# A Flamingo block on one core: where the first batch's stacks are loaded, the end of the preparation, and small parts of the projection work inside attention

### What does this kernel compute?

```python
x = x + tanh(g_xattn) * attention(layernorm(x), ctx)   # 16 heads of 16, B=4, 512 queries, 1024 keys
x = x + tanh(g_ffn)   * moe(layernorm(x))

def attention(query, key_value):                       # query 4x512x256, key_value 4x1024x192
    q = (query @ Wq + bq)...; k = (key_value @ Wk + bk)...; v = (key_value @ Wv + bv)...
    attn = softmax(clip(q k^T * 16**-0.5, -CLAMP, CLAMP))
    return (attn @ v) @ Wo + bo

def moe(h):                                            # normed = rms-normalised h, 2048 tokens
    shared = relu(normed @ sw1 + sb1) @ sw2 + sb2
    probs = sigmoid(normed @ router_w.T); top 2 of 8 experts, weights normalised
    return shared + sum of the two experts' relu(normed @ ew1 + eb1) @ ew2 + eb2, weighted
```

### Which lines change?

Three things are altered. The second half of the first batch's stacks (pairs 4 to 7) is loaded behind the last row store, and the first half's 16 loads go one behind each row store instead of three. The last batch's first V tile stands ahead of its two Q tiles; the check's sum on TensorE comes behind V tile 2 instead of 1, and two rounds of row statistics on VectorE stand at other places. In attention, each WO is issued in four parts and each TN in two, at steps 2, 3, 5, 6; 9, 10, 12, 13; 19, 20; 21, 22, and the logits and the places at 25 and 29 (before: 2, 9, 17, 20, 24, 28). VectorE's norm moves from step 13 to step 16.

```diff
@@ -400,15 +400,15 @@
             if n < B - 1:
                 PREP += [(n, K, i) for i in range(4)] + [(n, V, i) for i in range(4)] + [(n, TX, 0), (n, TX, 1)]
             else:
-                PREP += [(n, K, 0), (n, K, 1), (n, TX, 0), (n, TX, 1), (n, K, 2), (n, K, 3), (n, Q, 0), (n, Q, 1),
-                         (n, V, 0), (n, V, 1), (n, V, 2), (n, V, 3)]
+                PREP += [(n, K, 0), (n, K, 1), (n, TX, 0), (n, TX, 1), (n, K, 2), (n, K, 3),
+                         (n, V, 0), (n, Q, 0), (n, Q, 1), (n, V, 1), (n, V, 2), (n, V, 3)]
         FILLS = len(PREP)
-        STATS_AT = ((0, K, 0), (1, TC, 2), (1, V, 0), (2, K, 2))
+        STATS_AT = ((0, K, 0), (1, TC, 2), (2, TC, 0), (2, V, 0))
         FIRST_NORM = (0, K, 2)
         STAGED = [(n, kind, j) for n, kind, j in PREP if kind in (Q, K)]
         STAGES = len(STAGED)
         BY_ACT = (TX, TC, Q, K)
-        CHECK_1, CHECK_2, SQUARE_W = (B - 1, Q, 0), (B - 1, V, 0), 3
+        CHECK_1, CHECK_2, SQUARE_W = (B - 1, Q, 0), (B - 1, V, 1), 3
         SUMS = B + 2 + STAGES - KD
 
         def act_alone(f):
@@ -449,8 +449,10 @@
         POST = ((WO, 0), (WO, 1), (TN, 0), (TN, 1), (LOGITS, 0), (PLACES, 0))
         NORM_BEFORE = POST.index((TN, 0))
         WS = GROUPS * KT
-        POST_AT = [2, 9, 17, 20, 24, 28]
-        NORM_AT = 13
+        POST_PARTS = (4, 4, 2, 2, 1, 1)
+        PARTS_AT = ((2, 3, 5, 6), (9, 10, 12, 13), (19, 20), (21, 22), (25,), (29,))
+        POST_AT = [steps[-1] for steps in PARTS_AT]
+        NORM_AT = 16
 
 
 
@@ -500,6 +502,10 @@
         def post_slot(b, s):
 
             return POST_AT.index(s) if b > 0 and s in POST_AT else None
+
+        def part_slot(b, s):
+
+            return next(((i, steps.index(s)) for i, steps in enumerate(PARTS_AT) if b > 0 and s in steps), None)
 
         def after(n, kind, t):
 
@@ -604,7 +610,7 @@
 
 
             written = STAGED.index((0, Q, KD - 1)) + 1
-            first = stack_loads(0, 0, stack_in[0]) + stack_loads(0, 1, stack_in[1])
+            first = stack_loads(0, 0, stack_in[0])
             for s in range(STAGES):
                 write_rows(s)
                 if s == written + 1:
@@ -614,10 +620,9 @@
                     sp.wait_ge(wo_split, 1)
                     for i in range(DEEP):
                         sp.wait_ge(stage_out[i], outs(i, written))
-                if s > written:
-                    for _ in range(min(3, len(first))):
-                        load(*first.pop(0))
-            for one_load in first:
+                if s > written and first:
+                    load(*first.pop(0))
+            for one_load in first + stack_loads(0, 1, stack_in[1]):
                 load(*one_load)
             for i in range(DEEP):
                 sp.wait_ge(stage_out[i], outs(i, STAGES))
@@ -1834,22 +1839,30 @@
                             last = mm(dst[:, u * D:(u + 1) * D], c, w, start=(i == 0), stop=(i == 4))
                 last.then_inc(fill_done, 1)
 
+            WO_TERMS = [(a, b, k) for k in range(KD) for a, b in PASSES]
+
             def post(n, i):
+                for part in range(POST_PARTS[i]):
+                    post_part(n, i, part)
+
+            def post_part(n, i, part):
                 kind, t = POST[i]
-                dst = bank()
+                dst = mb_bank(fill[0]) if part else bank()
                 if kind == WO:
-                    pe.wait_ge(on_split, KD * (n + 1))
-                    for u in range(2):
-                        cols = slice((2 * t + u) * P, (2 * t + u + 1) * P)
-                        last = product(dst[:, u * D:(u + 1) * D], lambda a, k: on_p[a][:, k, cols],
-                                       lambda a, k: wo_p[a][:, k, :])
+                    if part == 0:
+                        pe.wait_ge(on_split, KD * (n + 1))
+                    u, first_half = part // 2, part % 2 == 0
+                    cols = slice((2 * t + u) * P, (2 * t + u + 1) * P)
+                    for a, b, k in WO_TERMS[0:3] if first_half else WO_TERMS[3:6]:
+                        last = mm(dst[:, u * D:(u + 1) * D], on_p[a][:, k, cols], wo_p[b][:, k, :],
+                                  start=(a, b, k) == WO_TERMS[0], stop=(a, b, k) == WO_TERMS[-1])
                 elif kind == TN:
-                    pe.wait_ge(normed_done, n + 1)
-                    for u in range(2):
-                        for k in range(KD):
-                            at = (u * KD + k) * P
-                            last = nc.tensor.transpose(dst[:, at:at + P],
-                                                       normed[:, n * QT + 2 * t + u, k * P:(k + 1) * P], ident[:, :])
+                    if part == 0:
+                        pe.wait_ge(normed_done, n + 1)
+                    for k in range(KD):
+                        at = (part * KD + k) * P
+                        last = nc.tensor.transpose(dst[:, at:at + P],
+                                                   normed[:, n * QT + 2 * t + part, k * P:(k + 1) * P], ident[:, :])
                 elif kind == PLACES:
                     pe.wait_ge(masks_done, n + 1)
                     m = mask_s[:, :, :].rearrange("p t e -> p (t e)")
@@ -1862,7 +1875,8 @@
                             cols = slice(BLK * j, BLK * (j + 1))
                             last = mm(dst[BLK * j:BLK * j + E, 0:QT * BLK].rearrange("e (t c) -> e t c", c=BLK),
                                       rw_t[:, k, :], n_t[:, :, k, cols], start=(k == 0), stop=(k == KD - 1))
-                last.then_inc(post_done, 1)
+                if part == POST_PARTS[i] - 1:
+                    last.then_inc(post_done, 1)
 
             def score(dst, i, a, g, kt):
 
@@ -1923,7 +1937,7 @@
                 if PREP[f] == (B - 1, V, 3):
                     pe.wait_ge(checks_done, 2)
                 prep(f)
-                if PREP[f] == (B - 1, V, 1):
+                if PREP[f] == (B - 1, V, 2):
                     pe.wait_ge(consts_set, 1)
                     pe.wait_ge(wo_split, 1)
                     pe.wait_ge(checks_done, 1)
@@ -1956,8 +1970,8 @@
                         if w + 2 < B * WS:
                             scores(w + 2)
                         values(w, prob_3)
-                        if (i := post_slot(b, s)) is not None:
-                            post(b - 1, i)
+                        if (at := part_slot(b, s)) is not None:
+                            post_part(b - 1, *at)
                         if w == B * WS - 3:
                             turn_x(0)
```

### What did one profiled run look like?

The page is one execution under the profiler, slowest core; times in us unless marked ns, Lnnn a source line. Parts: engine busy times, 40 slices in busy tenths (PEclk is TensorE's granted clock), DMA queues, the critical chain, the costliest instruction groups (busy, mean ns, idle before and its releaser), DMA issues.

```text
span 663.7 us, 13079 instructions
## 1 busy us (share of the span) xinstructions
PE 633.3 (95%) x4709; PEld 451.1 (68%) x4709; DVE 412.0 (62%) x760; ACT 526.2 (79%) x866; POOL 152.0 (23%) x183
## 2 busy tenths in 40 slices
PE   5999999999999999899999799999999999999995
PEld 4888522233332333333689799999999999999995
DVE  5998402033341335145788567888787888888785
ACT  3777799999997999899554278687989979887860
POOL 5664500003022102110421300232222212224100
PEclk9999999999997999999999799999999999999999
DMA  8999708392988284830101686777878787785184
GB/s 263 320 329 352 280 2 111 51 121 34 221 211 144 42 104 65 142 128 1 57 17 45 220 256 197 247 239 249 259 232 281 247 274 248 242 270 177 46 261 140
DMA packets 75203, 118.24 MB, mean 178 GB/s; under 512 B 11172, under 2 KB 55928, under 8 KB 73976
## 3 DMA queue, kind: packets, MB, share of 16 engines
q1 hardware_dynamic: 66912, 102.38, 56.3%
q0 software_dynamic: 4416, 13.13, 6.8%
q10 hardware_dynamic: 3800, 1.79, 1.1%
HBM read 85.75 MB, written 31.52 MB: 177 GB/s over the span
## 4 chain that ended last, share of the span: by engine, by line
PE 66%; ACT 12%; DVE 11%; issue 6%; DMA 4%; SPq 1%; another core or an unknown queue 0%; ACTq 0%; DVEq 0%
PE pv L1905 19%; PE sc L1870 14%; PE sc L1776 11%; PE sc L2034 6%; PE pv L2034 5%; ACT w_p L1032 3%; DVE w_p L1489 3%; ACT h_f L1078 3%; ACT h_p L1081 3%; PE sc L1834 2%; DMA b_sb<-in_L_ffn_eb 2%; DVE h_p L1620 2%; PE mb L1776 1%; PE sc L1828 1%; ACT w_p L1038 1%
## 5 line engine op out<-in xcount | busy, mean ns | idle before, releaser
L1048 ACT ACTIVATE prob<-sc 128x1024 f32<-128x1024 f32 x172 | 169.8, 1191 | 8.4 <-PE sc L1870 6.2
L1078 ACT ACTIVATE h_f<-sc,b_sb 128x256 f32<-128x256 f32 (+1 forms) x232 | 94.3, 484 | 76.4 <-issue 30.7
L1776 PE MATMUL sc<-xt_p,w_p 128*128 128x256 f32 x1104 | 140.8, 284 | 2.6 <-DVE xt_p L1137 1.3
L1776 PEld LDWEIGHTS sc<-xt_p,w_p 128*128 128x128 f32 x1104 | 133.6, 190 | 5.4 <-DVE xt_p L1137 4.0
L1870 PEld LDWEIGHTS sc<-q_stack,k_stack 48*128 48x128 f32 x512 | 45.6, 186 | 116.5 <-ACT prob L1048 59.7
L1870 PE MATMUL sc<-q_stack,k_stack 48*128 48x512 f32 x512 | 108.3, 479 | 3.9 <-ACT clip L1048 2.7
L914 POOL DMA_INDIRECT y_tok<-y_sb,y_row x36 | 57.0, 1583 | 203.4 <-DVE y_sb L1640 198.9
L1081 ACT ACTIVATE h_p<-sc,b_sb 128x256 fp32r<-128x256 f32 (+1 forms) x232 | 95.6, 501 | 0.0
L1620 DVE TENSOR_TENSOR h_p<-h_f,h_p 128x512 fp32r<-128x512 f32 x104 | 70.5, 686 | 40.3 <-ACT h_p L1081 38.9
L1048 ACT ACTIVATE clip<-sc 128x1024 f32<-128x1024 f32 x84 | 88.3, 1191 | 5.4 <-PE sc L1870 5.4
L1905 PE MATMUL pv<-prob,v 128*17 128x512 f32 x688 | 91.2, 603 | 0.3 <-DVE o_q L1446 0.2
(11 more groups left out here) (273 smaller groups left out, 658.7 us busy)
## 6 DMA issues: line engine op xcount, KB each, us to landing
w_raw<-in_L_ffn_ew SPq DMA_DIRECT2D x42, 1024.0 KB
k_stack<-k_rows SPq DMA_DIRECT2D x36, 256.0 KB, 10.9
k_rows<-stage_p SPq DMA_DIRECT2D x24, 256.0 KB, 4.5
q_stack<-q_rows SPq DMA_DIRECT2D x36, 128.0 KB, 11.7
y_tok<-zero_t POOLq DMA_DIRECT2D x8, 512.0 KB, 21.4
w_raw<-in_L_ffn_sw SPq DMA_DIRECT2D x4, 1024.0 KB
y_all<-y_tok SPq DMA_DIRECT2D x8, 512.0 KB, 7.9
x_in<-slot_x SPq DMA_DIRECT2D x15, 257.0 KB, 2.8
```

The costliest lines, as they stand in the source:

```text
L1048: nc.scalar.activation(prob_3[w % 3][u % 2][:, :, :], sc[u % 3][:, :, :], ACT.Exp, scale=SCALE).then_inc(exp_done, 1)
L1078: last = nc.scalar.activation(copy[:, m % len(ms), :], src[:, m % len(ms), :], ACT.Relu, bias=b1_sb[s % 3][:, m:m + 1])
L1776: last = mm(dst, lhs(a, k), rhs(b, k), start=(i == 0), stop=(i == len(todo) - 1))
```

### What were the times without the change?

| | before |
|---|---|
| median of 3 runs | 663.47 us (662.1 to 667.37) |
| the profiled execution's own time, and its span | 665.45 us, 663.7 us |
| granted clock of TensorE, mean | 0.988 |
| busy over the span: PE, DVE, ACT | 633.3, 412.0, 526.2 us |
| ACT busy in 110-132 us and in 205-220 us | 22.00 of 22, 13.24 of 15 us |
| granted clock in 190-205, 205-220, 220-235 us | 1.00, 0.77, 1.00 |
| PE and DVE busy in 60-70 us | 8.87 and 9.90 of 10 us |
| DMA share in 60-70 us | 1.02 |
| median from issue to landing, 40-90 us: k_stack<-k_first, q_stack<-q_first | 4.5 us, 4.5 us |

### What was expected?

The prediction took attention to be bound by ScalarE, with slack on TensorE. From 663.5 us it took 4.2 for projection idles and 1.5 for larger idles, preparation effects cancelling: 657.8, say 658 us, 8 times in 10 between 653.5 and 664.

### What happened to the run time?

New time over old: 1.0173, so slower.

The kernel became slower: 676.93 us (median of 10 runs, 674.42 to 678.31) against 664.77 us (10 runs, 662.1 to 669.34), a ratio of 1.0173 with a 95% interval of 1.0147 to 1.02. The profiled execution has a span of 677.0 us against 663.7 us.

The account below looks back on a forecast made before the run.

Parts of the forecast that it names:

- untouched: Rest of the kernel, beyond projection parts, large idles and preparation: claimed unchanged, with no term in the sum.
- a quarter of a projection: Attention on TensorE: each of four parts of an output projection takes about 0.42 us (1.68 / 4).
- 0.2 us of TensorE's slack in a step: Attention: TensorE can do a step in 1.62 us, ScalarE's exponentials need about 1.83, so the deficit builds slowly.
- six idles of 0.86 us: Attention: ScalarE idles at six whole projections, 5.2 us in all, of which 4.2 us counted as gained.
- The large idles: Attention: ScalarE idles 3.15 and 2.27 us at two of six projections; 1.5 us of the excess counted as gained.
- earlier row stores: End of preparation: fewer stack loads ahead let row stores go earlier, worth perhaps 1 us.
- a later start: Start of attention: sixteenth load and V before Q may bring the first exponential 1 us later, cancelling the store gain.
- the prediction's own rival: Start of attention: late sixteenth load delays it 5 us, parts save only 1; about 668 us; slower by over 1%: 0.04.

### Why was the prediction wrong?

The prediction said 658 us, 1% faster; the kernel took 676.93 us for 664.77, a ratio of 1.0173.

**The main cause: the places of the tokens, one step later.** The change moves the placing of the batch in front, which works out where its tokens go for the feed forward part, from step 28 to step 29 of 32. The prediction did not name this move; it took everything but the parts and the preparation as untouched, and so priced the move at nothing without a reason. With that one number changed and nothing else, the kernel took 670.24 us for 663.47, a ratio of 1.0098 (1.0063 to 1.0133), more than half of the 1.0173. It counts with the parts too: the attention half of the change measured 1.0150 (1.0106 to 1.0194), and with the logits and the places back at their old steps 1.0065 (1.0035 to 1.0094). The three shares taken apart, 0.34% for the preparation alone, 0.65% for the parts with the later norm and transposes, and 0.85% for the later logits and places, add up to 1.84%, close to the 1.73% measured.

The place starts GpSimd's scatter of the tokens, and ScalarE, the engine that paces attention, falls idle 6.4 to 7.7 us behind the scatter's first DMA, in the kernel before too. In kernels with a whole projection at step 2, the idle stretch is about twice as long with the place a step later: 4.4 to 5.0 us in all six stretches of three kernels (the place alone moved; all later steps; the second projection in parts), against 1.6 to 3.2 us in the six of three kernels with the old place (the kernel before; the preparation half; the loads alone). The means are 4.71 and 2.36 us; two stretches a run make 4.7 us. TensorE runs out of work behind it for 3.0 to 3.7 us at a time instead of 0.9 to 1.6. Stalls and clock together, attention's third and fourth batch took 132.2 us in the mean of the first three kernels and 126.7 in that of the others. A further 1.6 us go at the end of attention (8.3 for 6.7 us from the last exponential to the first relu), where TensorE waits 1.33 us for VectorE's work on the places. Together that is about the 6.8 us that the move costs.

The single trace of the kernel with the place alone moved shows this less cleanly than the three together. Its third batch took 65.0 us, no longer than the 65.2 of the kernel before, where the clock had fallen; its fourth took 65.9 for 62.3; and 4.6 us of its lateness stand ahead of the second batch, where nothing had been changed. Its execution, 674.63 us, was the slowest of the six.

**In the changed kernel itself the longer stall is seen once.** Its longest idles were 3.81 us in the third batch and 2.26 in the fourth, where the kernel before had 3.15 and 2.27, and yet the fourth batch lost the most, 6.1 us. There the idles lie behind the long one, 1.65, 1.99 and 1.05 us at half clock with parts in the steps. At the end of attention it lost 2.2 us, with a wait of 1.34 us for VectorE. That the late places cost time with the parts is shown by the measured ratios; by which way they cost it inside the third and the fourth batch is not.

**Parts cost their own time, and the gain was counted from the wrong end.** The prediction took a quarter of a projection for 0.42 us (1.68 / 4), set it against 0.2 us of TensorE's slack in a step, and counted 4.2 us gained from six idles of 0.86 us. The slack was right: TensorE does a step in 1.65 us (values to values, 143.10 to 144.75 in the kernel before) where ScalarE needs 1.83. The size of a part was not: a step with a part takes 2.20 us, so a part costs 0.55, and four of them 2.2 us, where the whole projection lengthens its step from 1.65 to 3.25 us, by 1.6. Eight parts in steps 2 to 13 make TensorE the slower engine there, and the idle of ScalarE comes in pieces of 0.25 us instead of 0.86. The second batch, which neither the scatter nor the clock touches, shows the balance: 61.7 us with parts, 61.2 in the kernel before, and 61.5 with the later steps alone and nothing in parts. Timeline of TensorE, kernel before, then after:

```profile
139.85 1.05 PE L1905 MATMUL pv<-prob,v 128*17 128x512 f32 x8
140.83 1.68 PE L1776 MATMUL mb<-wo_p,on_p 128*128 128x256 f32 x12
142.44 0.73 PE L1870 MATMUL sc<-q_stack,k_stack 48*128 48x512 f32 x4
143.10 1.05 PE L1905 MATMUL pv<-clip,v 128*17 128x512 f32 x8
144.08 0.73 PE L1870 MATMUL sc<-q_stack,k_stack 48*128 48x512 f32 x4
144.75 1.05 PE L1905 MATMUL pv<-prob,v 128*17 128x512 f32 x8
```

```profile
141.65 1.05 PE L1919 MATMUL pv<-prob,v 128*17 128x512 f32 x8
142.63 0.62 PE L1857 MATMUL mb<-wo_p,on_p 128*128 128x256 f32 x3
143.18 0.73 PE L1884 MATMUL sc<-q_stack,k_stack 48*128 48x512 f32 x4
143.85 1.05 PE L1919 MATMUL pv<-clip,v 128*17 128x512 f32 x8
144.83 0.62 PE L1857 MATMUL mb<-wo_p,on_p 128*128 128x256 f32 x3
145.38 0.73 PE L1884 MATMUL sc<-q_stack,k_stack 48*128 48x512 f32 x4
146.04 1.05 PE L1919 MATMUL pv<-prob,v 128*17 128x512 f32 x8
```

With the parts in place but the logits and the places at their old steps the kernel took 668.71 us, a ratio of 1.0065. In two pieces instead of four the second batch took 60.8 us, a gain of 0.4 on the kernel before, in one trace. So there the idea is worth less than half a microsecond a batch, where 1.4 was counted.

**The large idles were taken for something that the change might shrink.** ScalarE's 3.15 and 2.27 us stood in the profile before, one of them released by "remote", and the prediction counted 1.5 us gained there "not plainly the projection's". They follow the scatter: in all eleven traces they begin 6.4 to 7.7 us behind its first DMA, they moved by a step with the place, and the kernel before has none over 0.86 us in its second batch, where there is no scatter. The trace had them beside GpSimd's eight DMAs; whoever moves what starts those DMAs moves these stalls.

**The clock makes a short stall dear.** In the fourth batch of the kernel after, about 13 us at half clock begin between TensorE's idles of 1.38 and 1.05 us, in which a step with a part takes 3.93 us. Before, idles of 0.68 and 1.16 us in the same place were followed by none. "TensorE: Matmul & The Clock Gate" in the Trainium skill (What's actually happening) says that the lower clock is the resting state, that idleness brings it back, and that there are only two levels; this case's traces agree, whose clock records hold 0.50 and 1.00 only, and every fall in attention's third and fourth batch lies within an idle stretch of TensorE or less than 2 us behind one. But the length of one idle does not settle it: 2.29 us brought no fall in one kernel, 1.18 us brought one in another. How much of the loss beyond the stalls and the parts goes with the time at half clock, and how much each parted step adds to the chance of a fall, was not separated.

**The preparation.** A gain of 1 us from earlier row stores was to cancel 1 us of a later start. They did not cancel: alone this half took 665.32 us, a ratio of 1.0034 (1.0012 to 1.0057), or 2 us, and the loads without the new order of V and Q 1.0066. In the trace the start came 1.5 us later, and TensorE waited 2.38 us for the sixteenth load of the first half, the wait that the prediction's own rival named and priced at 5 us. How late the start is by that wait one trace does not say, as with the old preparation the first exponential came at 74.18 to 77.46 us in eight traces.

**What stays open** is why ScalarE idles during the scatter. Its scores were computed and its buffers free in the trace; VectorE, too, resumed late in the kernel before, 2.6 us behind the end of the projection it waited for. The times at which ScalarE resumes lie 8.6, 10.0 or 11.4 us behind the scatter's start in nearly all traces, about one DMA of the scatter apart. The scatter begins 4.3 us behind the first of the next stack loads with the place at step 29, 2.1 us with 28 (third batch), and the DMA share around the stretches is 0.9 to 1.1 in both. "DMA: Bandwidth & Descriptors" in the Trainium skill (SWDGE vs HWDGE vs iDMA) says that the queues fed by GpSimd and those fed by SyncE go to the same 16 engines, each of which takes them in turn. The trace agrees in that both move data in the same stretch (193-210 us before: 84.4% of the engines' time for one, 15.5% for the other). The loading of instructions is not seen: none of the 22 idle stretches has a packet of the instruction queues (q8, q14) in it, and in the kernel before there is none from 250 to 275 us. What holds ScalarE no run here shows; no kernel without the scatter was run.

### What carries over to other kernels?

Before work in small parts is placed between steps, measure a part as the lengthening of its step, not as a fraction of the whole: here 0.55 us for a quarter of 1.68. When a change shifts a schedule, list what every shifted item starts on other engines, and price the last item as carefully as the first; here the smallest shift, one step for the places, alone cost 1.0% (0.6 to 1.3), where the parts cost 0.65% (0.35 to 0.94). A large idle stretch without a plain releaser deserves its neighbours in the trace read before anything near it is moved.

### What did the runs show of the hardware?

ScalarE falls idle 6.4 to 7.7 us behind the first DMA of GpSimd's scatter in all the traces read for it, for 1.6 to 5.0 us, with its inputs ready. A group of three matmuls of 128x256 between other work costs TensorE 0.55 us against 0.40 for the same matmuls inside a group of twelve (1.6 / 4). Moving nothing but the placing of the tokens, and with it the start of the scatter, by one step of 1.83 us made a kernel of 663 us 1% slower.
